# Recurrent and expert layers: two experts by chunks, and an output norm moved into the expert loop

## The diff under test

It has four parts.

1. The last pair runs by chunks: (6, 0), (7, 0), (6, 1), (7, 1) and so on (LAST_PAIR). From the third of these eight on, each step takes a piece of the previous chunk's norm along: `last_dve` and `last_act` give the order. The sum's statistics and factor are read from PS directly; factor and mean go into one operation and reciprocal root and shift into another. The state's transposes, the product, the new x, its statistics and its norm move into the loop for chunks 0 to 2. Behind the loop TensorE's, ScalarE's and VectorE's order is written anew. RMS factors come in two groups (tiles 0 to 11, and 12 to 15), and ScalarE scales all sixteen tiles.
2. gamma and beta of all sixteen experts are loaded once, as rows copied to all 128 partitions (1 MB each), on SyncE's queue. In layer one's loop VectorE reads the expert's number once a tile, multiplies by gamma while it takes the output from PS (in place of the copy), and adds beta while it multiplies by the reciprocal root.
3. The last groups' roots and norms come a tile sooner (LAG): groups 9 and 10 by one tile, group 11 inside the loop.
4. At the end ScalarE issues the loads of `y2`; it scales `y1` by the first weight, VectorE multiplies `y2` by the second and adds in one operation per tile, and each chunk's last two operations come behind the next chunk's mix. The one-hot rows and the matmuls on them are gone.

```diff
+LAG = [2] * (len(GROUPS) - 4) + [1] * 2 + [0] * 2
...
+        LAST_PAIR = tuple((e, c) for c in range(C) for e in (E0 - 2, E0 - 1))
+        SUM_MM = Order(*((step, c) for c in range(C) for step in "RS"))
+        NORMS = Order(*((step, c) for c in range(C) for step in (2, 3)))
...
+            sp.wait_ge(ctx_ready, C)
+            sp.dma_start(gain_rows, gains[0].partition_broadcast(P)).then_inc(gains_in, 16)
+            sp.dma_start(shift_rows, gains[1].partition_broadcast(P)).then_inc(gains_in, 16)
...
+            def silu_sum(c):
+                act.wait_ge(norm2, (c + 1) * TC)
                 nc.scalar.activation(x1[:, c * TC:(c + 1) * TC, :], x1[:, c * TC:(c + 1) * TC, :], ACT.Silu)\
                     .then_inc(silu0, 1)
 
...
+            def last_act(i, f):
+                c = i // 2 - 1
+                if c < 0:
+                    return
+                if (i % 2, f) == (0, 0) and c > 0:
+                    root(3, c - 1)
+                elif (i % 2, f) == (0, 3):
+                    root(2, c)
+                elif (i % 2, f) == (1, 1):
+                    silu_sum(c)
+                elif (i % 2, f) == (1, 3) and c == LATE - 1:
+                    root(3, c)
+            for i, (e, c) in enumerate(LAST_PAIR):
+                for f in range(FT):
+                    rectify((E0 - 2) * C + i, e, c, f)
+                    last_act(i, f)
+            act.wait_ge(bias_seen, E0 * C * FT)
...
+            copy_turned2(0)
+            copy_turned2(1)
+            root(2, LATE)
+            root_means(0)
+            copy_turned2(2)
+            silu_sum(LATE)
+            act.wait_ge(norm3, LATE * TC)
             act.wait_ge(rms_inv, 1)
+            scale_tiles2(0, 2 * TC)
+            root(3, LATE)
+            scale_tiles2(2 * TC, LATE * TC)
+            copy_turned2(LATE)
+            root_means(1)
+            for c in range(LATE):
+                gain_turned2(c)
             act.wait_ge(norm3, T)
-            for t in range(T // 2):
-                nc.scalar.activation(hN[:, t, :], xn2[:, t, :], ACT.Copy, scale=rms[:, t:t + 1]).then_inc(h_norm, 1)
+            act.wait_ge(rms_inv, 2)
+            scale_tiles2(LATE * TC, T)
             act.wait_ge(route_exp, 1)
             nc.scalar.activation(rp[:, :, :], rp[:, :, :], ACT.Exp).then_inc(route_exp, 1)
...
-                    if n == min(group[-1] + 2, NT - 1):
+                    if n == min(group[-1] + max(LAG[i], 1), NT - 1):
                         roots(i)
+            nc.scalar.activation(table_set[:, :], table_set[:, :], ACT.Silu)
+            act.wait_ge(s_gated, C)
+            act.wait_ge(y_out, 16 * NT)
+            load_rows(act, 1, y2)
+            def scale_rows(c):
+                act.wait_ge(rows_back[c], 16 * 2)
+                for t in range(c * TC, (c + 1) * TC):
+                    nc.scalar.activation(y1[:, t, :], y1[:, t, :], ACT.Copy, scale=wgt[:, 0, t:t + 1])\
+                        .then_inc(rows_scaled, 1)
+            scale_rows(0)
...
+            def summed(c):
+                return PS[:, c, :].rearrange("p (t d) -> p t d", t=TC)
             def sum_stats(c):
...
+                dve.wait_ge(sum_mm, SUM_MM.n("R", c))
+                norm_stats(summed(c), c)
+            def gain_sum(c):
+                for i in range(TC):
+                    t = c * TC + i
+                    last = v.scalar_tensor_tensor(x1[:, t, :], summed(c)[:, i, :], moments[:, t, 0:1], row("ln2_g"),
+                                                  ALU.subtract, ALU.mult)
+                    if i < TC - 1:
+                        ch.did(last)
+                last.then_inc(sum_used, 1)
+            def shift_sum(c):
+                dve.wait_ge(ln_std, 2 * C + NORMS.n(2, c))
+                ch.step(v.reciprocal(rstd[:, c * TC:(c + 1) * TC], rstd[:, c * TC:(c + 1) * TC]))
+                dve.wait_ge(sum_used, c + 1)
+                for t in range(c * TC, (c + 1) * TC):
+                    v.scalar_tensor_tensor(x1[:, t, :], x1[:, t, :], rstd[:, t:t + 1], row("ln2_b"),
+                                           ALU.mult, ALU.add).then_inc(norm2, 1)
+            def add_states(c):
                 dve.wait_ge(silu0, c + 1)
...
+                dve.wait_ge(sum_mm, SUM_MM.n("S", c))
+                v.tensor_tensor(chunk(x1, c), chunk(x1, c), summed(c), ALU.mult).then_inc(sum_dve, 1)
...
+            def last_dve(i, f):
+                c, final = i // 2 - 1, i // 2 == LATE
+                if c < 0:
+                    return
+                if i % 2 == 0:
+                    if f == 0 and c > 0:
+                        third_apply(c - 1)
+                    elif f > 0:
+                        (add_residual, sum_stats, gain_sum)[f - 1](c)
+                elif f == 0:
+                    shift_sum(c)
+                elif f == (1 if final else 2):
+                    add_states(c)
+                elif f == (2 if final else 3):
+                    third_stats(c)
+                elif f == 3:
+                    third_apply(c)
+            for i, (e, c) in enumerate(LAST_PAIR):
+                for f in range(FT):
+                    weigh((E0 - 2) * C + i, e, c, f)
+                    last_dve(i, f)
+            add_residual(LATE)
+            mean_squares(0)
+            sum_stats(LATE)
+            gain_sum(LATE)
+            shift_sum(LATE)
+            mean_inverses(0)
+            add_states(LATE)
+            third_stats(LATE)
+            third_apply(LATE)
+            mean_squares(1)
+            mean_inverses(1)
...
+                e = experts[n] = expert(n)
                 dve.wait_ge(yt_mm, n + 1)
                 if n >= RING:
                     dve.wait_ge(y_out, 16 * (n - RING + 1))
-                v.tensor_copy(y_ring[:, r, :], PS[:, YB + n % 2, 0:P]).then_inc(yt_dve, 1)
-                dve.wait_ge(yt_dve, n + 1)
-                ch.step(v.bn_stats(y_st[:, r, :], y_ring[:, r, :]))
+                y = PS[:, YB + n % 2, 0:P]
+                ch.step(v.bn_stats(y_st[:, r, :], y))
                 ch.step(v.bn_aggr(y_mom[:, r, :], y_st[:, r, :]))
+                v.scalar_tensor_tensor(y_ring[:, r, :], y, y_mom[:, r, 0:1], gain_rows[:, bass.ds(e * P, P)],
+                                       ALU.subtract, ALU.mult).then_inc(yt_dve, 1)
...
-                    last = v.tensor_scalar(y_ring[:, r, :], y_ring[:, r, :], y_mom[:, r, 0:1], y_rstd[:, r:r + 1],
-                                           ALU.subtract, ALU.mult)
+                    e = experts[n]
+                    last = v.scalar_tensor_tensor(y_ring[:, r, :], y_ring[:, r, :], y_rstd[:, r:r + 1],
+                                                  shift_rows[:, bass.ds(e * P, P)], ALU.mult, ALU.add)
...
-                    if n == group[-1] + 3 and i < len(GROUPS) - 2:
+                    if n == group[-1] + LAG[i] + 1:
...
+            def mix_rows(c):
+                dve.wait_ge(rows_back[c], 16 * 2)
+                for t in range(c * TC, (c + 1) * TC):
+                    dve.wait_ge(rows_scaled, t + 1)
+                    last = v.scalar_tensor_tensor(y2[:, t, :], y2[:, t, :], wgt[:, 1, t:t + 1], y1[:, t, :],
+                                                  ALU.mult, ALU.add)
+                    if t < (c + 1) * TC - 1:
+                        ch.did(last)
+                ch.settle()
+                last.then_inc(mixed, 1)
+            def add_experts(c):
+                dve.wait_ge(silu1, c + 1)
+                ch.step(v.tensor_tensor(chunk(y2, c), chunk(y2, c), chunk(s1, c), ALU.mult))
+                v.tensor_tensor(chunk(x_sb, c), chunk(x_sb, c), chunk(y2, c), ALU.add).then_inc(done, 1)
+            mix_rows(0)
             for c in range(C):
...
+                if c + 1 < C:
+                    mix_rows(c + 1)
+                add_experts(c)
...
+            def experts_last():
+                units, at = len(LAST_PAIR) * FT, (E0 - 2) * C
+                for u in range(units):
+                    n = u + 2
+                    if n < units:
+                        e, c = LAST_PAIR[n // FT]
+                        hidden(at + n // FT, e, e % 2, c, n % FT, E0 // 2)
+                    i, f = u // FT, u % FT
+                    e, c = LAST_PAIR[i]
+                    add_up(at + i, e, e % 2, c, f, E0 // 2, e == E0 - 1)
+                    if i >= 2 and (i % 2, f) == (0, 1):
+                        turn_sum(i // 2 - 1)
+                    if i >= 2 and (i % 2, f) == (1, 0):
+                        turn_state(i // 2 - 1)
...
+            turn_norm(0)
+            turn_norm(1)
+            turn_sum(LATE)
+            logits(0)
+            logits(1)
+            turn_norm(2)
+            logits(2)
+            turn_state(LATE)
+            turn_scaled(0)
+            turn_scaled(1)
+            turn_norm(LATE)
+            turn_scaled(2)
+            logits(LATE).then_inc(second_mm, 1)
```

More of the change, by code:

```diff
@@ L876, in _ @@
                     late_act(k, f)
[L877 removed]
+            with act.Fori(2, E0 - 2) as e:
```

(7 more changed lines are left out.)

301 lines of the change are left out of this document (97 added, 204 removed).

## What the kernel has to compute

```python
y = einsum(relu(x @ w1[e] + b1[e]), w2[e]) + b2[e]      # e = 0..7
f0 = layernorm(x + sum(probs[e] * y[e]), ln2_g, ln2_b)
```

```python
for ei in range(16):
    h = silu(xf @ W1[ei]) * (xf @ W3[ei]);  y = h @ W2[ei]
    y = (y - mean(y)) * rsqrt(var(y) + EPS) * gamma[ei] + beta[ei]
    out = out + combine[:, ei:ei + 1] * y               # combine: two weights a token
```

## Where the time went without the edit

| | |
|---|---|
| median of three runs | 1208.86 us |
| profiled execution | 1212.35 us |
| its span, first to last instruction | 1210.6 us |
| TensorE busy | 1129.3 us (93%) |
| VectorE busy | 915.2 us (76%) |
| ScalarE busy | 805.2 us (67%) |
| POOL busy | 346.8 us (29%) |
| mean granted TensorE clock | 0.955 |

### One profiled run, no edit

How to read it: one execution, slowest core, us unless ns; L and a number is a source line. 1 busy time by engine, 2 the same in 40 slices (tenths; PEclk the granted TensorE clock), 3 DMA queues, 4 the chain that set the end, 5 groups by cost and what they waited for, 6 DMA issues and landing times.

```text
span 1210.6 us, 19401 instructions
## 1 busy us (share of the span) xinstructions
PE 1129.3 (93%) x6417; PEld 471.0 (39%) x6417; DVE 915.2 (76%) x1403; ACT 805.2 (67%) x1490; POOL 346.8 (29%) x860
## 2 busy tenths in 40 slices
PE   5979999999999999999999999999999677899995
PEld 2412222222222222222222345444444353899994
DVE  3589999999999999999999754333334879466665
ACT  2668898888888888888888854333333444255551
POOL 0376653243222342222322110000000011356651
PEclk9779999999999999999999999999999869899995
DMA  3313321032100322102011222100000011467743
GB/s 113 138 28 81 89 72 55 31 94 55 47 29 28 87 60 49 33 32 67 29 31 36 71 80 126 35 18 18 17 17 1 0 36 51 150 210 238 236 130 115
DMA packets 65253, 85.81 MB, mean 71 GB/s; under 512 B 28562, under 2 KB 39834, under 8 KB 64898
## 3 DMA queue, kind: packets, MB, share of 16 engines
q1 hardware_dynamic: 54306, 69.95, 18.3%
q0 software_dynamic: 10208, 13.45, 4.8%
q10 hardware_dynamic: 646, 1.23, 0.3%
HBM read 58.79 MB, written 25.76 MB: 70 GB/s over the span
## 4 chain that ended last, share of the span: by engine, by line
PE 40%; issue 33%; POOL 19%; DVE 7%; ACT 1%; DMA 1%; POOLq 0%; SPq 0%; ACTq 0%; DVEq 0%
PE PS L1691 9%; PE PS L1701 9%; PE PS L1869 7%; POOL neg_m L635 6%; POOL big L449 4%; PE PS L1879 3%; POOL big L467 2%; PE PS L1466 1%; PE PS L1815 1%; DVE mx L1052 1%; POOL m_cols L640 1%; POOL m_cols L642 1%; POOL m_rest L641 1%; POOL m_rest L643 1%; POOL m_cols L644 1%
## 5 line engine op out<-in xcount | busy, mean ns | idle before, releaser
L1052 DVE TENSOR_REDUCE mx<-PS 128x1 f32<-128x1024 f32 x512 | 593.9, 1213 | 21.4 <-PE PS L1538 10.3
L1553 PE MATMUL PS<-big 59*128 59x512 bf16 x1024 | 295.1, 387 | 7.3 <-ACT xnT L812 1.6
L1538 PE MATMUL PS<-big 56*128 56x512 bf16 x1024 | 202.0, 385 | 15.5 <-DVE mx L1052 8.5
L812 ACT ACTIVATE ctx_sb<-PS 128x512 f32<-128x512 f32 x344 | 187.8, 604 | 23.2 <-PE PS L1553 23.2
L812 ACT ACTIVATE xn<-PS 128x512 f32<-128x512 f32 x340 | 185.7, 604 | 26.2 <-PE PS L1553 26.2
L812 ACT ACTIVATE xnT<-PS 128x512 f32<-128x512 f32 x340 | 185.6, 605 | 21.6 <-PE PS L1553 21.6
L1553 PEld LDWEIGHTS PS<-big 59*128 59x128 bf16 x1024 | 72.7, 93 | 323.2 <-ACT ctx_sb L812 98.2
L1182 DVE TENSOR_TENSOR ctx_sb<-big,PS 128x512 f32<-128x512 f32 x128 | 87.9, 687 | 132.2 <-PE PS L1701 78.2
L864 ACT ACTIVATE big<-PS,col_sb 128x512 f32<-128x512 f32 x128 | 87.9, 687 | 133.0 <-PE PS L1691 119.9
L635 POOL TENSOR_SCALAR neg_m<-mx 128x1 f32<-128x1 f32 x256 | 68.6, 287 | 371.6 <-DVE mx L1052 371.6
L1691 PE MATMUL PS<-big,w_bufs 128*128 128x512 f32 x256 | 133.5, 604 | 0.1
(11 more groups left out here) (263 smaller groups left out, 1119.7 us busy)
## 6 DMA issues: line engine op xcount, KB each, us to landing
big<-in_w_in SPq DMA_DIRECT2D x47, 512.0 KB
o_dram<-o_sum SPq DMA_DIRECT2D x64, 256.0 KB, 2.3
big<-parts_dram POOLq DMA_DIRECT2D x42, 128.0 KB, 4.6
w_bufs<-in_w SPq DMA_DIRECT2D x16, 256.0 KB, 2.6
big<-in_w_out SPq DMA_DIRECT2D x2, 2048.0 KB, 11.6
w_bufs<-o_dram SPq DMA_DIRECT2D x3, 1024.0 KB, 5.0
big<-parts_dram SPq DMA_DIRECT2D x62, 48.0 KB
big<-m_dram SPq DMA_DIRECT2D x128, 3.0 KB
```

The source lines that it names most:

```text
L812: nc.scalar.activation(probs[i % SLOTS][:, r, :], PS[:, SB + n % SLOTS, :], ACT.Exp, scale=DH ** -0.5).then_inc(exp_done, 1)
L1052: v.tensor_reduce(mx[:, b % 2, 2 * u + half:2 * u + half + 1], PS[:, MB + 2 * half:MB + 2 * half + 2, :].rearrange("p b n -> p (b n)"), AX ...
L1538: mm = pe.matmul(PS[:, MB + 2 * half + k, :], q_all[rows_of, h, t * P:(t + 1) * P], k_all[rows_of, h, half * CH:(half + 1) * CH], start=Tr ...
L1553: pe.matmul(PS[:, SB + n % SLOTS, :], k_all[rows_of, h, at:at + P], q_all[rows_of, h, qc * CH:(qc + 1) * CH], start=True, stop=True).then_ ...
```

## A guess before measuring

It took VectorE's norm chain behind layer zero, TensorE in layer one's expert loop and the drained pipeline at the end as bounds. Terms -12.2, +0.8 and -4.6 sum to -16.0 from 1208.86, giving 1192.9 us, range 1187 to 1201.

## Measured

The edit saved 1.2% of the run time.

The changed kernel took 1195.59 us, the median of four runs (1191.83 to 1198.57); the kernel before took 1209.2 beside it. The ratio is 0.9884, 95% interval 0.9853 to 0.9916. The forecast was 1192.9 with a range of 1187 to 1201. The profiled execution took 1197.08 us (span 1195.2; before 1212.35, span 1210.6), mean granted clock 0.962.

A forecast was written before the change was run, and what follows sets the result against it.

The forecast's parts named there:

- Loop of the last pair: Layer zero's last expert pair, by chunks: loop ends 3.4 us later, at 957.3, with 2 us taken for stalls.
- Loop to logits: From the last pair's loop end to the logits read: 15.6 us at half clock instead of 32.5.
- Exp: Behind the logits: ScalarE's queue starts Exp at +18.25 with VectorE's input ready at +17.0, giving back 1.25 us.
- The later stages are copied unchanged ... so nothing else is late: From the mask on: everything comes 12.2 us earlier; U on TensorE is ready by +23 against the mask at +25.5.
- Part 2: Gain, shift and expert read in layer one's loop: VectorE 2.32 of TensorE's 2.79 us a tile, no cost.
- Rival A: The expert read binds VectorE in layer one's expert loop: +10 us, 1203 in all; chance .13.
- Rival C: Slower than before: read not overlapped in layer one's loop, plus register work ahead of gain and shift, 1210.3 to 1215; chance .06.
- Part 3: Last groups of layer one's loop: scatters 0.8 us later, gate for tile 46 1.2 late; bounds -1, +3.
- Part 4: The kernel's end: VectorE's stretch 11.2 to 11.5 us instead of 16.0, term -4.6; bounds -3, -6.
- B: The last pair becomes a VectorE bound, waits in both directions: 4 to 7 us of stalls, 1195 to 1198; chance .10.
- D: Chunk 2's norms slip out of the last pair's loop, chain behind two chunks long: 5 us more, 1198; chance .05.
- The page's drain: Skill page adds about 1.38 us drain per ScalarE table load: 5.5 us more for four changes, 1198; prediction rejected it.

The follow-up runs named there:

- again: The changed kernel with no edit, run again for a second profile and more times: 1193.88 us, 0.9869 of the kernel before.
- Order: Changed kernel with three steps at the norm's end reordered (state transposes before chunk 2's logits, last root and Exp sooner): 1194.64 us, 0.9858 of the kernel before.
- w_first: The kernel of Order, with three of TensorE's four W products ahead of its wait for the mask: 1192.04 us, 0.9840 of the kernel before.
- norm_only: The kernel before with only the last pair by chunks and the norm in its loop: 1200.45 us, 0.9915 of the kernel before.
- lag_old: Changed kernel with roots and norms of groups 9 and 10 a tile later, as before the change: 1196.20 us, 0.9877 of the kernel before.
- no_read: Changed kernel without VectorE's read of the expert's number; every tile takes expert 0's gain and shift: 1195.69 us, 0.9859 of the kernel before.
- three_reads: Changed kernel with two more, unused reads of the expert's number per tile on VectorE: 1217.70 us, 1.0051 of the kernel before.
- rest_only: The kernel before with gain and shift in the loop, last groups sooner and the new end, norm between layers as before: 1206.62 us, 0.9966.
- spin_all: Changed kernel with idle bfloat16 matmuls in TensorE's waits (15 in the norm, 8 before K, 32 before the first tile): 1194.88 us, 0.9849.

## Review

### Why the prediction was right, and where it wasn't

The forecast was a fall of 16.0 us; the stretches that the change touches fell by 15.9 ("again", with 2.3 for the step to the row load). By medians and ratios it is 14 (.0116 of 1209) and 16 (.0131). That 1195.59 is 2.7 over 1192.9 is within the scatter of runs, which I had taken as small from three runs of before; in the two traces the difference lies in the first 900 us. The range of 1188 to 1197.5 was called that of the terms' bounds, but these add up to 1186.4 and 1199.9. That the sum holds to .1 us is in part luck, as the terms show.

- **Loop of the last pair.** Forecast +3.4, measured +3.27. Sixteen more transposes of .109 are 1.75. The two last add_ups are .62 and 1.03 over their pace of .43, 1.65 for the 2 that I took, where before lost .40.
- **Loop to logits.** Forecast 15.6, measured 15.86. The chain within isn't the one I wrote: VectorE waited 1.81 us for the state's transposes, which stood behind the logits of chunk 2 in TensorE's queue (L1251). ScalarE's root, which I had a microsecond late, wasn't: it waited .38 for VectorE. One lateness took the other's place (the root is done 10.7 behind the loop, for 10.6), and the number held by luck. Half clock held, as assumed.
- **Exp.** Forecast +1.25, measured +.95.
- **"The later stages are copied unchanged ... so nothing else is late": this step failed.** I had checked only U against the mask. From mask to `te_i` it became 28.2 us from 26.9, 1.35 later. The instructions are the same, their clock isn't: the W rows behind the mask take 4.74 us for 3.60, 1.14 of the 1.35, with 0.50 from 984 to 986 where it had been 1.00. TensorE already set the recurrence before (its wait of 1.41), so this is paid in full. Order and w_first show it: what was gained ahead of the mask partly ended in that queue, and moving W in front, where it ran at clock 1.00, gives 3 us. Most of the 1.35 was made good by something else that I hadn't seen: tile 0 to 46 takes .88 us less in norm_only (133.45 against 134.33), all of it in the first three tiles, where 32 hidden matmuls take 5.26 us (L1955 at 1025.05 in the changed kernel) instead of 6.37 (L1869 at 1033.89); the clock is back sooner relative to them. That is luck of the execution: lag_old, the same program up to there, has 29.8 to `te_i` and 7.48 for the first three tiles, where "again" has 28.27 and 6.78, and before 26.89 and 7.36. Together part 1 measured -11.7 for -12.2 in norm_only; an execution like lag_old's has some 2 us less.
- **Part 2.** The zero held (no_read: .27 us over the loop). The exposed share was .28 by my estimate; nothing shows it in TensorE. The upper bound of .97 a tile was too high; .60 is what an exposed read costs. VectorE's tile of 2.32 was too high as well: back to back it is 1.53 us, and with its share of the groups' norms 1.95 (the 7.8 for four tiles of three_reads' theory). Rival A was rightly a rival, two reads further on. Rival C's register work is there, .17 ahead of each gain (.04 with a constant), and hidden; ahead of the shift there is next to none.
- **Part 3.** Forecast +.8; rest_only has +.09, +1.30 and -.63 from `te_i` to the last scatter, +.76; .28 of it is in the first three tiles, which this part doesn't touch. Counted from the last hidden matmul, the last scatter is .7 later (13.3 for 12.6). Gate 46 was 1.33 late for 1.2.
- **Part 4.** Forecast -4.6, measured -4.57 in rest_only (22.62 to 18.05). In the changed kernel VectorE's stretch is 10.7 us for 16.0, and starts .8 later behind the row load.
- **Rivals.** B: stalls of 1.65, not 4 to 7. D: only chunk 3 was left behind the loop. The page's drain: Exp starts at 977.19, .02 behind the end of its load at 975.89, and gate 46 at 1163.32 behind 1162.03. The drain of 1.38 us that the Trainium skill adds ("ScalarE: Activation LUTs", What ACT_TABLE_LOAD costs) appears at none of these changes; the 1.28 us of the load itself agree.

### What to carry to other kernels

When a chain is shortened, look at the queue behind the next wait: TensorE, which had stood .93 us in front of the mask, then stood 1.8 to 3.2, with work queued behind that doesn't need it, and did that work at a lower clock. Putting it first gave 3.0 us, idle matmuls .35 and .14. Price an added read by what stands beside it on its engine: the first was free, the second cost .08 us a tile, the third .29. And compare stretches between the same instructions of two traces before reading a difference of spans: here the touched part of two executions agreed within .4 us a row while the spans differed by 3.5. Do it for more than two: a third, lag_old's, was 1.5 off in one row.

### What was not expected

- The runs of the changed kernel scatter by nearly 7 us. In the two traces the difference is in untouched code, and stretches of half clock differ in place and length (0.89 and 1.00 from 715 to 730 in two executions of one program); what sets them, and how much of the scatter is theirs, stays open.
- A register read on VectorE's queue is a load of .303 us, but .60 from one operation to the next when nothing covers it; where the gain's row is addressed by a register, the idle time ahead of it is .16 us from 1100 to 1150 (2.8 over 18), against .04 with a constant (.7 over 19); ahead of the shift, addressed the same way, it is .04 (.7 over 20) against .01 (.2 over 20).
- The time from issue of the last scatter to the row load that waits for it was 3.77 us once and 2.29 to 2.31 in the twelve other traces. Why it was 3.77 in the first trace of before stays open.
- Before the change the clock was 0.50 for 11 us in which TensorE was busy 10.88, with transposes and logits; with spin_all's 15 idle bfloat16 matmuls in the norm it stayed at 1.00 from 955 to 975. What makes the difference wasn't tried.
